# Three graph layers with their 88 groups written out in the program, in place of a loop with registers and branches

## The chip, the cores and the metric

The kernel runs on one core of one Trainium2 chip. The metric is device time in microseconds from launch to end. Three runs of the kernel before took 4095.51, 4095.98 and 4096.78 us; the median is 4095.98 us.

## The reference

The program is four blocks with a residual each, all in float32: a graph network of three layers on 1250 nodes and 20000 edges, sorted by target node; a mixture of 8 experts, two of them taken for each token; a graph attention network of two layers with four heads; and a second mixture of experts. The change lies in the first block alone. Cut to what matters, one layer of it is:

```
xl = x @ Wl[k] + bl[k]
xr = x @ Wr[k] + br[k]
ef = ea2 @ We[k]
m = leaky_relu(xl[src2] + xr[dst2] + ef, 0.2)
logit = m @ att[k]
alpha = segment_softmax(logit, dst2, n)
out = segment_sum(xl[src2] * alpha[:, None], dst2, n) + b_out[k]
x = relu(layer_norm(out + x) * gamma[k] + beta[k])
```

`src2` and `dst2` are the edges with one loop for each node. 512 features go through all of it.

## The kernel before

Each engine has its own program, and they wait for each other by semaphores that count up. The edges are placed in 88 groups of 256 slots (NSUP = 88), so that all edges of a group go to the same block of 128 target nodes; the block's number is read from a table, `nidx`. A group is two tiles of 128 edges, four groups are a batch (BAT = 4), and there are 22 batches.

For each layer k the engines run the same sequence of steps c, one group a step:

- POOL (`gathers`, lines 651 to 709) gathers the rows of `xl` for the two tiles of a group from HBM by an indirect DMA each (line 701), into a ring of 24 buffers. It waits before it until the group twelve earlier has been summed. Once in four groups it also finishes a batch's logits by a chain of small operations (lines 656 to 676), and copies the next indices (line 680).
- PE (`flow`, lines 971 to 1042) makes the preactivations of two tiles (lines 984 and 985), the weighted sum of the group eight steps earlier (LAG = 8, line 1018), and once in four steps the masked logits (lines 989 to 1000) and the maxima at the edges (line 1007).
- DVE (`flow`, lines 1437 to 1507) adds the gathered rows and takes the logits (lines 1448 and 1451), merges a group's weighted sum into its target block (`merge`, line 1485), and once in four steps runs the running maximum (`running_maxima`, lines 1459 to 1466, with the helper `split` at lines 1310 to 1316) and the exponents (lines 1472 and 1474). Within a chain it waits for its own last operation by the helper `settle` (line 118).
- ACT (`flow`, lines 778 to 826) does the exponentials and builds the weights of a group's tiles (lines 786 to 818).

Only the first 12 steps and those from step 84 on are written out. Steps 12 to 83 are a loop of six passes (LOOPS = 6) whose body holds twelve steps (SLOTS = 12). In the body every place in memory and every value that a wait looks for depends on the pass, through these two functions:

```
def lin(i, per, c):
    return c if i is None else i * per + c
def span(i, per, c, n):
    return slice(c, c + n) if i is None else bass.ds(i * per + c, n)
```

With i = None they are constants; with i the loop's register, the sequencer works them out before the instruction. `Steps.loop` does the same for `settle`. Steps 88 to 95 only finish the groups that lag. The block's number is read from `nidx` into a register in both cases (lines 977 on PE and 1478 on DVE).

After the layers come loops that are not changed: over the tiles of the first expert block (lines 747, 888, 1186 and 1743) and over its experts in the second.

Of the kernel before, what the change touches and what calls it, by code (L numbers as in the profile page):

```python
# [20 lines left out]
NSUP = (E + NT * (SUP - 1)) // SUP  # L21
# [7 lines left out]
BATCHES = NSUP // BAT  # L29
SLOTS = 12  # L30
LAG = 8
LOOPS = (NSUP - SLOTS) // SLOTS
TAIL = SLOTS * (LOOPS + 1)
HS = 257
STEPS_IN_BODY = 21
XW = D + 4
H, C = 4, 256
HC = H * C
# [56 lines left out]
# [8 lines that stand above are left out]
# [30 lines left out]
def build(nc, a, out):  # L133
    ctx = ExitStack()
    with ctx:
# [487 lines left out]
        def _(pool):  # L623
# [21 lines left out]
            F = Steps(pool, s_pool)  # L645

            def settled():
                F.settle()
                pool.sem_inc(s_pass, 1)

            def gathers(k, table):

                def finished_logits(i, b):

                    at = span(i, 2 * SLOTS, UN * b, UN)
                    pool.wait_ge(s_st, lin(i, 2 * SLOTS, COLS * k + NT + UN * (b + 1)))
                    pool.sem_inc(s_pass, 1)
                    u0 = UN * b % (2 * SLOTS)
                    for lo, hi in ((0, 3), (3, 6), (6, 8)) if u0 == 16 else ((0, 8),):
                        if u0 < 16:  # L660
                            al = XRT[:, XW * u0:XW * (u0 + UN)].rearrange("p (t d) -> p t d", d=XW)[:, :, D]
                        else:
                            region, r0 = ((XRT, XW * 16), (RW, 1536), (RB, 0))[lo // 3]
                            al = region[:, r0:r0 + XW * (hi - lo)].rearrange("p (t d) -> p t d", d=XW)[:, :, D]
                        r = Rt[:, span(i, 2 * SLOTS, UN * b + lo, hi - lo)]
                        F.step(pool.tensor_tensor(r, r, al, ALU.add))
                    settled()
                    F.step(pool.tensor_tensor(Rt[:, at], Rt[:, at], Eat[:, at], ALU.add))
                    settled()
                    F.step(pool.tensor_copy(lp[:, 0:GT], Rt[:, at]))  # L670
                    settled()
                    F.step(pool.tensor_tensor(lrest, Rt[:, at], lp[:, 0:GT], ALU.subtract))
                    settled()
                    F.step(pool.tensor_copy(lp[:, GT:2 * GT], lrest))
                    settled()
                    pool.tensor_tensor(lp[:, 2 * GT:3 * GT], lrest, lp[:, GT:2 * GT], ALU.subtract).then_inc(s_lp, 1)

                def indices(i, b, at):
                    src = slots[:, span(i, SLOTS * 2, b * UN, UN), 0:1].bitcast(I32)
                    pool.tensor_copy(idxr[:, UN * at:UN * at + UN], src.rearrange("p t c -> p (t c)")).then_inc(s_idx, 1)  # L680

                def supers(i, first, count):
                    for c in range(first, first + count):
                        b, at = c // BAT, c // BAT % 3
                        if c % BAT == 0:
                            pool.wait_ge(s_idx, lin(i, SLOTS // BAT, BATCHES * k + b + 1))
                        if i is not None or c >= SLOTS:
                            pool.wait_ge(s_pb, lin(i, SLOTS, NSUP * k + c - SLOTS + 1))
                        pool.sem_inc(s_pass, 1)
                        if c % BAT == BAT - 1 and c > BAT:  # L690
                            finished_logits(i, b - 1)
                        if c % BAT == BAT - 1 and (i is not None or b + 1 < BATCHES):
                            for used in range(c - 11, c - 7):
                                if used >= 0:
                                    pool.wait_ge(s_g[used % SLOTS], lin(i, 32, arrived(k, used)))
                            pool.sem_inc(s_pass, 1)
                            indices(i, b + 1, (at + 1) % 3)
                        for j in range(2):
                            u = 2 * c + j
                            index = idxr[:, UN * at + u % UN:UN * at + u % UN + 1]  # L700
                            pool.indirect_dma_start(ring[u % (2 * SLOTS)], None, table,  # L701
                                                    bass.IndirectOffsetOnAxis(ap=index, axis=0)).then_inc(s_g[c % SLOTS], 16)

                indices(None, 0, 0)
                supers(None, 0, SLOTS)
                with pool.Fori(0, LOOPS) as i, F.loop(i, LOOPS, 17):
                    supers(i, SLOTS, SLOTS)
                supers(None, TAIL, NSUP - TAIL)
                finished_logits(None, BATCHES - 1)

            for k in range(3):
# [46 lines left out]
        def _(act):  # L758
# [19 lines left out]
            def flow(k):  # L778
# [38 lines left out]
                        act.wait_ge(s_lt, lin(i, per, at))  # L817
                        act.copy(lpT[0:3 * GT, :], bank(7, P)[0:3 * GT, :]).then_inc(s_ltc, 1)

                for c in range(SLOTS):  # L820
                    step(None, c)
                with act.Fori(0, LOOPS) as i:
                    for c in range(SLOTS, 2 * SLOTS):
                        step(i, c)
                for c in range(TAIL, NSUP + LAG):
                    step(None, c)

            def keep_running(i, h, q, half):
# [113 lines left out]
        def _(pe):  # L942
# [28 lines left out]
            def flow(k):  # L971
# [4 lines left out]
                def preactivation(i, c):  # L976
                    n = pe.value_load(nidx[0:1, span(i, SLOTS, c, 1)], min_val=0, max_val=NT - 1)
                    for j in range(2):
                        t = 2 * c + j
                        b = bank(t % 3)  # L980
                        if t >= 3:
                            pe.wait_ge(s_zd, lin(i, 2 * SLOTS, ADDS * k + NT + t - 2))
                        for part in range(3):
                            mmul(b, onehots(i, t, 1), xr3f[:, bass.ds(n * (3 * D) + part * D, D)], start=(part == 0), stop=False)  # L984
                        mmul(b, eaT[:, span(i, SLOTS * 2 // 4 * P, t // 4 * P, P)], wez[:, t % 4, :], start=False, stop=True).then_inc(s_z, 1)  # L985

                def transposed_logits(i, b):
                    pe.wait_ge(s_lp, lin(i, SLOTS // BAT, BATCHES * k + b + 1))
                    mmul(bank(7, P)[0:3 * GT, :], lp, identb, start=True, stop=True).then_inc(s_lt, 1)
# [32 lines left out]
                def step(i, c):  # L1022
                    b = c // BAT - 1
                    if c < NSUP:
                        preactivation(i, c)
                    if c % BAT == 1 and 0 <= b < BATCHES:
                        transposed_logits(i, b)
                    if c >= LAG:
                        weighted_sum(i, c - LAG)
                    if 0 <= b < BATCHES:  # L1030
                        if c % BAT == 1:
                            masked_logits(i, b)
                        if c % BAT == 2:
                            maxima_at_edges(i, b)

                for c in range(SLOTS):
                    step(None, c)
                with pe.Fori(0, LOOPS) as i:
                    for c in range(SLOTS, 2 * SLOTS):
                        step(i, c)  # L1040
                for c in range(TAIL, NSUP + LAG):
                    step(None, c)

# [236 lines left out]
        def _(dve):  # L1281
            v = nc.vector
            S = Steps(dve, s_dve)
# [153 lines left out]
            def flow(k):  # L1437
# [51 lines left out]
                def step(i, c):  # L1489
                    b = c // BAT - 1  # L1490
                    if 0 <= b < BATCHES:
                        if c % BAT == 2:
                            running_maxima(i, b)
                        if c % BAT == 3:
                            exponents(i, b)
                    if c < NSUP:
                        logits(i, c)
                    if c >= LAG:
                        merge(i, c - LAG)

                for c in range(SLOTS):
                    step(None, c)
                with dve.Fori(0, LOOPS) as i, S.loop(i, LOOPS, STEPS_IN_BODY):
                    for c in range(SLOTS, 2 * SLOTS):
                        step(i, c)
                for c in range(TAIL, NSUP + LAG):
                    step(None, c)

            for k in range(3):
# [379 lines left out]
def arrived(k, c):  # L1889

    uses = -(-(NSUP - c % SLOTS) // SLOTS)
    return 32 * (uses * k + c // SLOTS + 1)
# [56 lines left out]
```

## Time and profile before

| | |
|---|---|
| profiled execution | 4096.9 us |
| its span, first to last instruction | 4095.0 us |
| granted TensorE clock, mean | 0.907 of full speed |
| PE busy | 3181.4 us (78%) |
| DVE busy | 2274.5 us (56%) |
| ACT busy | 1068.7 us (26%) |
| POOL busy | 968.2 us (24%) |

The three layers' passes over their groups lie at about 600 to 980, 1130 to 1520 and 1670 to 2050 us of the span. Shares of the whole span are means over stages that differ: what bounds a layer is seen in a table of its own stretch. A busy PE is modelled from pipelined matmuls and is not PE at its peak. Register, branch and semaphore instructions are carried by an engine's sequencer (a q behind the engine's name) and don't count as its busy time. "issue" as the end of an idle time means that the engine waited for nothing that the profile shows.

### The profile page before, as it was taken

To read this page: it belongs to the slowest core of one execution; us is meant where nothing else is said; L and a number is where in the kernel's file an instruction comes from. 1 tells how busy PE (TensorE), PEld (TensorE's weight loads), DVE (VectorE), ACT (ScalarE), POOL (GpSimd) and SP (SyncE) were. 2 spreads that over 40 slices of the span, in tenths; PEclk is the share of its full clock that TensorE was granted. 3 is DMA by queue.
4 is the path that set the end of the run, shared out by engine and by line. 5 is a ranking of instruction groups with operands and counts; after the bars stand their busy time and mean duration, and the time that the engine had idled before them with its cause. 6 is when DMAs were issued, how large, how long until landed. Compare 5 with 4: busy or idle time off the path is not lost.

```text
span 4095.0 us, 50568 instructions
## 1 busy us (share of the span) xinstructions
PE 3181.4 (78%) x12583; PEld 1771.1 (43%) x12584; DVE 2274.5 (56%) x5144; ACT 1068.7 (26%) x2453; POOL 968.2 (24%) x1360
## 2 busy tenths in 40 slices
PE   5205659996799977899928999996289974997998
PEld 2003325554355543455524444443166533664444
DVE  6107679997798876999750000005666237643233
ACT  0005524442033430244401111112166203650000
POOL 5770026551155521555410000001000000000000
PEclk9659979998899998999959999997699987997999
DMA  3010024442244431444338888863210111000000
GB/s 76 2 33 1 0 89 132 124 124 62 70 125 120 116 87 44 120 125 125 86 130 311 305 317 310 306 220 102 100 51 1 48 47 52 1 29 24 21 31 35
DMA packets 145422, 419.84 MB, mean 103 GB/s; under 512 B 19361, under 2 KB 24200, under 8 KB 144521
## 3 DMA queue, kind: packets, MB, share of 16 engines
q1 hardware_dynamic: 93385, 262.69, 17.4%
q0 software_dynamic: 51760, 152.37, 14.3%
q10 hardware_dynamic: 144, 3.28, 0.2%
q8 instruction: 51, 0.84, 0.1%
q14 instruction: 82, 0.67, 0.0%
HBM read 387.91 MB, written 30.19 MB: 102 GB/s over the span
## 4 chain that ended last, share of the span: by engine, by line
PE 37%; DVE 11%; issue 6%; ACT 3%; DMA 1%; POOL 1%; DVEq 0%; POOLq 0%; SPq 0%; ACTq 0%; PEldq 0%
PE PS L1152 9%; PE PS L1231 6%; PE PS L1168 5%; PE PS L1268 3%; PE PS L1275 3%; PE PS L1018 3%; DVE RO L1787 3%; ACT RB L933 2%; PE PS L1241 2%; PE PS L984 2%; DVE RB L1812 1%; DVE RO L1774 1%; DVE RO L1806 1%; PE PS L1126 1%; DVE st L1289 1%
## 5 line engine op out<-in xcount | busy, mean ns | idle before, releaser
L701 POOL DMA_INDIRECT XRT<-xl_d,idxr x423 | 418.5, 989 | 189.9 <-issue 120.8
L984 PE MATMUL PS<-XRT,RO 128*128 x1584 | 433.4, 383 | 37.3 <-DVE RW L1448 25.3
L1231 PE MATMUL PS<-RA,RB 128*128 128x257 f32 x1600 | 402.1, 396 | 59.2 <-DVE RB L1812 54.9
L1018 PE MATMUL PS<-XRT,RW 128*128 128x257 f32 x1692 | 415.1, 386 | 40.8 <-DVE RA L1485 37.5
L1231 PEld LDWEIGHTS PS<-RA,RB 128*128 128x128 f32 x1600 | 289.0, 191 | 172.0 <-DVE RB L1812 100.6
L1018 PEld LDWEIGHTS PS<-XRT,RW 128*128 128x128 f32 x1692 | 309.3, 190 | 119.3 <-issue 54.1
L1451 DVE SCALAR_TENSOR_TENSOR RW<-RW,RB 128x512 f32<-128x512 f32 x528 | 344.0, 688 | 0.0
L1448 DVE TENSOR_TENSOR RW<-PS,XRT 128x512 f32<-128x512 f32 x423 | 275.2, 685 | 17.9 <-issue 12.8
L1731 DVE TENSOR_TENSOR RA<-XRT,PS 128x512 f32<-128x512 f32 x54 | 37.1, 688 | 414.7 <-ACT XRT L870 414.7
L1485 DVE SCALAR_TENSOR_TENSOR RA<-RA,first,PS 128x514 f32 x264 | 198.0, 750 | 73.0 <-PE PS L1018 67.3
L984 PEld LDWEIGHTS PS<-XRT,RO 128*128 (+1 forms) x1584 | 146.0, 98 | 200.6 <-issue 41.9
L813 ACT ACTIVATE RW<-RW 128x128 f32<-128x128 f32 x528 | 230.4, 483 | 0.7 <-ACT RW L807 0.2
L1060 PE MATMUL PS<-RW,XRT 128*128 128x512 f32 x480 | 209.7, 599 | 0.0
L1203 PE MATMUL PS<-RW,XRT 128*128 128x512 f32 x480 | 208.0, 592 | 1.6 <-ACT XRT L775 1.6
L637 POOL DMA_INDIRECT slots_d<-RO x160 | 191.6, 1197 | 61.0 <-issue 43.7
L985 PE MATMUL PS<-RW 128*128 128x512 bf16 x528 | 201.8, 382 | 0.0
L1152 PE MATMUL PS<-RW,XRT 128*128 128x512 f32 x448 | 199.4, 599 | 0.7 <-ACT XRT L864 0.7
L933 ACT ACTIVATE RB<-XRT,al 128x384 f32<-128x384 f32 (+1 forms) x240 | 156.0, 650 | 151.1 <-PE PS L1231 151.1
L807 ACT ACTIVATE RW<-cf,slots 128x128 f32<-128x128 f32 x528 | 182.4, 392 | 33.4 <-ACT RW L798 16.6
L1168 PE MATMUL PS<-XRT 128*128 128x512 f32 x432 | 190.0, 592 | 0.7 <-ACT XRT L875 0.7
L1152 PE MATMUL PS<-RA,XRT 128*128 128x512 f32 x416 | 182.9, 592 | 0.7 <-ACT XRT L864 0.7
L958 PE MATMUL PS<-cf,RA 128*128 128x128 f32 x240 | 52.6, 378 | 168.1 <-DVE RA L1305 119.8
(313 smaller groups left out, 4570.9 us busy)
## 6 DMA issues: line engine op xcount, KB each, us to landing
XRT<-in_L_ffn_w_down SPq DMA_DIRECT2D x27, 2048.0 KB, 12.2
RW<-in_L_ffn_w_gate SPq DMA_DIRECT2D x14, 2048.0 KB, 8.5
RW<-in_L_ffn_w_up SPq DMA_DIRECT2D x14, 2048.0 KB, 13.2
RA<-in_L_ffn_w_gate SPq DMA_DIRECT2D x13, 2048.0 KB, 8.8
RA<-in_L_ffn_w_up SPq DMA_DIRECT2D x13, 2048.0 KB, 13.6
XRT<-m_d SPq DMA_DIRECT2D x16, 640.0 KB, 9.0
RW<-in_L_ffn_W SPq DMA_DIRECT2D x16, 512.0 KB, 4.5
xl_d<-RA SPq DMA_DIRECT2D x6, 1290.0 KB, 6.3
```

The lines of the kernel that those rows point to most:

```text
L701: pool.indirect_dma_start(ring[u % (2 * SLOTS)], None, table, bass.IndirectOffsetOnAxis(ap=index, axis=0)).then_inc(s_g[c % SLOTS], 16)
L813: last = act.activation(wring[:, t % 4, :], wring[:, t % 4, :], ACT.Relu, scale=Wn[:, span(i, 2 * SLOTS, t, 1)], bias=Wt[:, span(i, 2 * SL ...
L933: act.activation(wts[c % 3][:, 0:w], srow[h][:, t0:t0 + w], ACT.Exp, bias=al2[:, 3, h, n:n + 1]).then_inc(s_ee, 1)
L984: mmul(b, onehots(i, t, 1), xr3f[:, bass.ds(n * (3 * D) + part * D, D)], start=(part == 0), stop=False)
L1018: last = mmul(bank(5 + half, HS), wring[:, t % 4, :], ring[t % (2 * SLOTS)][:, HS * half:HS * half + HS], start=(j == 0), stop=(j == 1))
L1060: last = mmul(bank(2 * (n % 2) + side), xT[:, c, n * P:n * P + P], w[:, c, :], start=(c == 0), stop=(c == KC - 1))
L1152: last = mmul(bank(2 * h + side), xgT[:, u, c, :], wt[:, c, 512 * h:512 * h + 512], start=(c == 0), stop=(c == KC - 1))
L1168: last = mmul(bank(7), hidT[:, c, :], wd[u][:, c, :], start=(c == 0), stop=(c == HB0 - 1))
L1203: last = mmul(bank(2 * (n % 2) + side), xTg[:, c, n * P:n * P + P], w[:, c, 512 * side:512 * side + 512], start=(c == 0), stop=(c == kc - 1))
L1231: last = mmul(bank(4 * (g % 2) + j, C + 1), wts[c % 3][:, j * P:j * P + P], hx4[:, s, h, :], start=(s == 0), stop=(s == NT - 1))
L1448: v.tensor_tensor(zr[:, j, :], bank((2 * c + j) % 3), ring[(2 * c + j) % (2 * SLOTS)][:, 0:D], ALU.add).then_inc(s_zd, 1)
L1451: v.scalar_tensor_tensor(zr[:, j, :], zr[:, j, :], 0.0, att, ALU.max, ALU.mult, accum_out=Rt[:, span(i, 2 * SLOTS, 2 * c + j, 1)]).then_in ...
```

## The change

On POOL, ACT, PE and DVE the loop of a layer goes; its steps are written out with i = None, as the first and the last were. The functions of a step stay as they are. Two constants and the count of DVE's steps in the body, which only the loop needed, go too. Shown are all four engines.

```diff
-LOOPS = (NSUP - SLOTS) // SLOTS
-TAIL = SLOTS * (LOOPS + 1)
 HS = 257
-STEPS_IN_BODY = 21
...
                 indices(None, 0, 0)
-                supers(None, 0, SLOTS)
-                with pool.Fori(0, LOOPS) as i, F.loop(i, LOOPS, 17):
-                    supers(i, SLOTS, SLOTS)
-                supers(None, TAIL, NSUP - TAIL)
+                supers(None, 0, NSUP)
                 finished_logits(None, BATCHES - 1)
...
-                for c in range(SLOTS):
-                    step(None, c)
-                with act.Fori(0, LOOPS) as i:
-                    for c in range(SLOTS, 2 * SLOTS):
-                        step(i, c)
-                for c in range(TAIL, NSUP + LAG):
+                for c in range(NSUP + LAG):
                     step(None, c)
...
-                with pe.Fori(0, LOOPS) as i:
-                    for c in range(SLOTS, 2 * SLOTS):
-                        step(i, c)
-                for c in range(TAIL, NSUP + LAG):
+                for c in range(NSUP + LAG):
                     step(None, c)
...
-                with dve.Fori(0, LOOPS) as i, S.loop(i, LOOPS, STEPS_IN_BODY):
-                    for c in range(SLOTS, 2 * SLOTS):
-                        step(i, c)
-                for c in range(TAIL, NSUP + LAG):
+                for c in range(NSUP + LAG):
                     step(None, c)
```

## Rows read from the trace of the kernel before

**Rows 1.** The page: its span, and the chain that ended last, by engine.
```profile
span 4095.0 us, 50568 instructions
PE 37%; DVE 11%; issue 6%; ACT 3%; DMA 1%; POOL 1%; DVEq 0%; POOLq 0%; SPq 0%; ACTq 0%; PEldq 0%
```

**Rows 2.** View of line 1485, merges 4 to 76 of each layer (ns; first, last start).
```profile
L1485 DVE SCALAR_TENSOR_TENSOR RA<-RA,first,PS x73: 749/750/753, 633.3 to 938.0; 128x514 f32 x73
...
L1485 DVE SCALAR_TENSOR_TENSOR RA<-RA,first,PS x73: 750/750/751, 1160.7 to 1481.1; 128x514 f32 x73
...
L1485 DVE SCALAR_TENSOR_TENSOR RA<-RA,first,PS x73: 749/750/753, 1704.5 to 2009.7; 128x514 f32 x73
```

**Rows 3.** The same line, five merges: behind the loop, twice; at a layer's start, twice.
```profile
L1485 DVE SCALAR_TENSOR_TENSOR RA<-RA,first,PS x5: 744/750/751, 938.0 to 953.9; 128x514 f32 x5
...
L1485 DVE SCALAR_TENSOR_TENSOR RA<-RA,first,PS x5: 743/749/751, 2009.7 to 2025.7; 128x514 f32 x5
...
L1485 DVE SCALAR_TENSOR_TENSOR RA<-RA,first,PS x5: 745/750/751, 616.9 to 633.3; 128x514 f32 x5
...
L1485 DVE SCALAR_TENSOR_TENSOR RA<-RA,first,PS x5: 747/750/751, 1688.2 to 1704.5; 128x514 f32 x5
```

**Rows 4.** Table by stretch, layer 2: us; busy PE, PEld, DVE, ACT, POOL; PEclk; DMA.
```profile
1704.48:2006.64 302.16, 291.99 (x1517) 177.83 (x1515) 278.45 (x677) 125.05 (x374) 178.02 (x275) 1.00 0.47 125
...
1688.16:1701.12 12.96, 12.96 (x73) 7.84 (x71) 12.19 (x30) 5.07 (x17) 9.10 (x13) 1.00 0.58 155
...
2009.73:2022.77 13.04, 12.45 (x68) 7.48 (x66) 12.28 (x34) 5.26 (x18) 2.07 (x3) 1.00 0.17 42
```

**Rows 5.** Timeline of DVE in layer 0's loop: start, us, instruction [idle before].
```profile
924.94 0.75 DVE L1485 SCALAR_TENSOR_TENSOR RA<-RA,first,PS 128x514 f32 x1 [0.34 <-PE PS L1018]
...
927.55 0.23 DVE L1461 TENSOR_TENSOR_SCAN RW<-first,RW  x1 [0.31 <-DVE RW L1459]
927.94 0.18 DVE L1310 TENSOR_SCALAR RW<-RW 128x4 bf16 x1 [0.16 <-DVE RW L1461]
...
928.91 1.29 DVE L1448 TENSOR_TENSOR RW<-PS,RW 128x512 f32<-128x512 f32 x2
```

**Rows 6.** The same timeline behind the loop, where the steps are written out.
```profile
941.77 0.75 DVE L1485 SCALAR_TENSOR_TENSOR RA<-RA,first,PS 128x514 f32 x1 [0.23 <-PE PS L1018]
...
943.99 0.23 DVE L1461 TENSOR_TENSOR_SCAN RW<-first,RW 128x8 f32<-128x8 f32 x1
...
945.04 1.28 DVE L1448 TENSOR_TENSOR RW<-PS,XRT 128x512 f32<-128x512 f32 x2
```

**Rows 7.** Views of lines 118 and 1459, layer 2's loop: the sequencer's instructions.
```profile
L118 DVEq ALU_OP  x102: 40/40/40, 1710.7 to 2003.3; - x102
...
L1459 DVEq FUSED_REGOPS  x36: 87/91/94, 1708.7 to 1998.0; - x36
```

**Rows 8.** Layer 1: timeline of DVE behind a branch; its waits in the loop.
```profile
1266.25 1.29 DVE L1448 TENSOR_TENSOR RW<-PS,XRT 128x512 f32<-128x512 f32 x2 [2.47 <-issue]
...
DVE RW L1448 <- issue: 12.8, 5, 2.7
```

**Rows 9.** DMA view: packets, MB, share of an instruction queue; loops of layers 0, 1.
```profile
q14 instruction: 6, 0.05, 0.0%
...
q14 instruction: 31, 0.25, 0.2%
```

**Rows 10.** DMA view and waits, 3440 to 3720 us (written-out graph-attention code).
```profile
q8 instruction: 8, 0.13, 0.2%
...
PEld PS L1231 <- issue: 6.5, 10, 0.9
```

**Rows 11.** Waits in layer 2's loop, POOL: us in total, times, longest.
```profile
POOL RW L666 <- DVE RW L1451: 38.7, 17, 2.5
...
POOL XRT L701 <- PE PS L1018: 17.2, 13, 1.5
```

**Rows 12.** Table by stretch, first expert block's loop (columns as in rows 4).
```profile
2270.00:2700.00 430.00, 430.00 (x1182) 203.09 (x1181) 40.60 (x59) 52.78 (x100) 22.06 (x38) 1.00 0.83 310
```

More of the change, by code:

```diff
@@ L1034, in step @@
                             maxima_at_edges(i, b)
-                for c in range(SLOTS):
-                    step(None, c)
-                with pe.Fori(0, LOOPS) as i:
-                    for c in range(SLOTS, 2 * SLOTS):
-                        step(i, c)
-                for c in range(TAIL, NSUP + LAG):
+                for c in range(NSUP + LAG):
                     step(None, c)
@@ L1499, in step @@
                         merge(i, c - LAG)
-                for c in range(SLOTS):
-                    step(None, c)
-                with dve.Fori(0, LOOPS) as i, S.loop(i, LOOPS, STEPS_IN_BODY):
-                    for c in range(SLOTS, 2 * SLOTS):
-                        step(i, c)
-                for c in range(TAIL, NSUP + LAG):
+                for c in range(NSUP + LAG):
                     step(None, c)
```

## The prediction, made before the changed kernel was run

> **What bounds the kernel now.** I read the page first: one core, span 4095.0 us, and the chain that ended last lies on PE for 37% and on DVE for 11% [rows 1]. That is a mean over many stages, so I then took only what the change touches: the three layers' passes over 88 groups. Line 1485, the merge, runs once for each group, in order, and its start times are a clock for the pass. Its view by line shows how long the 72 groups laid in the loop take: 633.3 to 938.0, 1160.7 to 1481.1 and 1704.5 to 2009.7, that is 304.7, 320.4 and 305.2 us, together 930.3 us [rows 2]. (73 starts are 72 distances. The merges of 4 to 75 stand eight steps behind, so from merge 4 to merge 76 the steps are exactly those of the loop's body.)
>
> The same view of the groups that are written out already gives the pace without a loop: after the loop, four steps with the full work of a loop step take 15.9 and 16.0 us (938.0 to 953.9, 2009.7 to 2025.7) [rows 3]. In the loop four take 304.7 / 18 = 16.93, 17.80 and 16.96 us. The reader is to see two things there: a pass is slower by about one microsecond in four groups inside the loop, and layer 1 is slower by another 15 us than its two twins, which do the same.
>
> The table by stretch says who is the bound at each pace. In the loop of layer 2 PE is busy for 291.99 of 302.16 us and DVE for 278.45. In the first three steps of layer 2, written out, PE is busy for 12.96 of 12.96 us, at a granted clock of 1.00; after the loop it has 12.45 of 13.04, with a few matmul records missing [rows 4]. So written-out steps are bound by PE alone, and the loop adds stalls on top of it.
>
> **What the change removes, part by part.**
>
> *The registers in DVE's chain.* Every fourth step DVE runs the running maximum: two reductions, a scan and five tiny operations that wait for each other. In the loop the merge before it starts at 924.94 and the next 512-wide addition at 928.91: 3.97 us. The scan sits idle for 0.31 us before it, the operation at line 1310 for 0.16 [rows 5]. Written out, the same stretch runs from 941.77 to 945.04: 3.27 us, and the view puts no idle time before either [rows 6]. The difference of 0.70 us in four groups is what the sequencer does between a wait and the operation behind it: a register operation of 40 ns for the wait's threshold (line 118, 102 times in layer 2) and 87 to 94 ns for a moving address (line 1459) [rows 7]. They are serial because each stands behind the wait of the one before. The rest of the 16.95 - 15.95 = 1.0 us is spread over the other steps.
>
> *The branches.* In layer 1 the first addition behind the backward branch starts after 2.47 us of idle time, which nothing but issue ended, and the waits list 12.8 us in five such cases, longest 2.7 [rows 8]. Five is the number of times that the body is repeated after its first pass (LOOPS is 6). The instruction queue explains it: 31 fetches in layer 1's loop, against 6 in layer 0's [rows 9]. Layer 1's body lies so that DVE must fetch its code again in every pass. With no branch this is gone: 12.8 of the 15.4 us that layer 1 has over its twins.
>
> *PE, ACT, POOL.* Their registers go as well. I cost that at nothing by itself: PE is already back to back in the written-out steps, and DVE's and PE's gains can't be added. POOL is covered: in layer 2 it waits 38.7 us for DVE's logits before the line 666 and 17.2 us for PE before its gathers [rows 11], some 56 us in 302, or 3.1 us in four groups. A faster pace takes about 1.0 us of that away, and the cover holds. What remains is not touched: the value loads of `nidx` (lines 977 and 1478) stay, since the target block is still read from a register.
>
> *What is added.* 88 groups written out for each layer on four engines, in place of 28 (12 ahead of the loop, 12 in its body, 4 behind it): more code to fetch in a straight line. The nearest rows from both sides: below, nothing (a layer's first steps and the tails are written out and PE shows no gap in them [rows 4]); above, 0.9 us for each fetch, the longest issue wait of PE in the graph-attention stage of 3440 to 3720, where 8 blocks of PE's code arrive and the ten waits at line 1231 together are 6.5 us [rows 10]. I take nothing: those are waits of the weight load, which runs beside the matmul ahead of it, and the pace in rows 3 is measured over straight code, to which the start of layer 2 is nearest, since all engines work in it.
>
> **The sum.** 3 x 18 x 15.95 = 861.3 us in place of 930.3: 69.0 us less. The four steps at a layer's start take 16.4 and 16.3 us (616.9 to 633.3, 1688.2 to 1704.5) [rows 3]; their last one goes into the loop; of the 0.4 us over 15.95 I take 0.3 as the price of that entry, 0.9 in all. The profiled execution took 4096.9 us (1.9 around its span), so 4096.9 - 69.0 - 0.9 = 4027.0. The median of the runs shown is 0.9 lower than that execution, which is inside what I can resolve; I keep 4027. What is late next is PE: its four-group work of about 15.95 us at full clock is the floor, and no further shortening of DVE's chain would show.
>
> For the ends: at 15.9 us the layers take 858.6 and the time is 4024. If the straight pace were that of a layer's start, 16.4 with its loop entry, they take 885.6 and the time is 4096.9 - 44.7 = 4052.
>
> **The rivals.**
>
> *Another limit in the middle of a layer* (0.14, 4052). At a layer's start and end the gathers are ahead or finished, so no row shows a full written-out step with all five engines in their steady state. If POOL's chain of logits or the gathers set the pace there, it would be between 16.0 and 16.4; for it speaks that the starts take 16.3 to 16.4. Against it: in that very stretch PE is busy for all of 12.96 us [rows 4], with POOL gathering; and POOL has its 3.1 us of slack [rows 11].
>
> *Only the branch stalls go* (0.05, 4081). If the chain's waits cost the same with constants, layers 0 and 2 stay and layer 1 falls to its twins: 4096.9 - 15.4 = 4081.5. Against it stand rows 5 and 6, the same instructions at the two paces.
>
> *Straight code stalls at each block* (0.05, the slower side). The mechanism: DVE reaches the end of the code that it holds and waits for the next block as it did behind layer 1's branch. Layer 1's loop fetched 31 times in six passes, five in twelve groups [rows 9]; at that density 72 groups are 30 blocks, 90 in three layers, and at 2.47 us each [rows 8] that is 222 us: 4027 + 222 = 4249. It decides from 69.9 / 90 = 0.78 us a block upward. Against it: of the five fetches in a pass of layer 1 only the one behind the branch stalled DVE (five waits in the whole loop), and PE crosses 8 blocks in rows 10 with no wait over 0.9 us. So the block after the next is on its way before it is needed.
>
> *A later loop lands badly* (0.04, 4054). The longer code moves every later block boundary on PE, DVE, ACT and POOL. The loop of the first expert stage (lines 1186 and 1743) is bound by PE: 430.00 of 430.00 us busy in the stretch shown [rows 12]. If it were cut as layer 1's body is now, its 11 backward branches would cost 11 x 2.47 = 27 us: 4054. Against it: its body is two tiles, with 59 DVE rows in ten passes [rows 12], where the layer's body has 677 in six [rows 4]; so small a body spans few blocks however it lies.
>
> The Trainium skill, "Runtime: NRT & Kernel Launch", section "Instruction fetch mechanics", has the rule behind the last two: an engine prefetches in sequence only, the next block while it runs the current one, and a taken branch to code outside the blocks held must wait for a fetch. By that rule alone the big body would stall in every layer; the trace agrees for layer 1 and not for layer 0, with its 6 fetches [rows 9]. By the rule a straight pass never stalls, which is my forecast; a small loop that straddles a boundary would be the fourth rival's 4054.
>
> **How the numbers follow.** The forecast has 0.72, with 4020 to 4036 as its own range; the others 0.14, 0.05, 0.05 and 0.04 as given. A change under 0.2% (8 us) can't be told from none here. Faster takes the forecast, the first two rivals and the last: 0.95; of the straight-code rival I give 0.01 to prices that just cancel the gain and 0.04 to slower. The range of 8 in 10 begins at 4019, a few us under the low end of the sum (4024), for what later stages may do when they start at other times, and ends at 4053 to hold the middle-of-layer case.
>
> **What would show it.** Right: the merges 4 to 76 take about 287 us in each layer, all three alike; PE is busy without a gap through the layer; the 2.47 us wait at line 1448 is gone; the idle before the scan is under 0.1 us; q14 and q8 fetch in a straight layer at an even pace, and no wait of PE or DVE begins at one. The stages behind the layers have the same lengths as now. Wrong: a layer of over 295 us with waits at POOL's line 676 or at the gathers (the first rival); issue waits on DVE or PE at regular distances (the third); or a first expert stage that is longer than before (the fourth).

## The result, and the profile after

The changed kernel takes 4035.34 us (median of four runs, 4032.53 to 4038.45), the kernel before 4096.38 (4095.51 to 4097.0). The ratio is 0.985, with a 95% interval of 0.9836 to 0.9864: 61 us, or 1.5%, faster. The profiled execution took 4032.5 us at a granted clock of 0.907, its span 4030.7. Against the profiled execution of before that is 64.3 us of span, and I account for those first.

Lines have moved: 1485 is now 1469, 1448 is 1432, 1459 and 1461 are 1443 and 1445, 984 is 973, 1018 is 1007, 666 is 663 and 701 is 698. Line 984 is now the second matmul of the mask (995 before). In the experiments the lines shift again; the merge is always the line with 73 entries.

The span by the page of the changed kernel; against [rows 1] it counts some 6500 instructions fewer:

```profile
span 4030.7 us, 44017 instructions
```

The view of the merge line, merges 4 to 76 of each layer, answers to [rows 2] (durations in ns, then first and last start):

```profile
L1469 DVE SCALAR_TENSOR_TENSOR RA<-RA,first,PS x73: 741/749/752, 632.9 to 923.3; 128x514 f32 x73
...
L1469 DVE SCALAR_TENSOR_TENSOR RA<-RA,first,PS x73: 741/748/752, 1144.7 to 1435.5; 128x514 f32 x73
...
L1469 DVE SCALAR_TENSOR_TENSOR RA<-RA,first,PS x73: 740/749/752, 1656.8 to 1947.3; 128x514 f32 x73
```

They take 290.44, 290.78 and 290.44 us (the unrounded stretches stand in the next table), 871.7 together in place of 930.3: 58.6 of the 64.3 us. Layer 1 has become like its twins. The other 5.7 us lie between the same merges outside: 0.5 ahead of layer 0, 1.3 from layer 0's merge 76 to layer 1's merge 4, 2.1 from layer 1 to layer 2, 1.9 behind. What made them shorter was not traced.

The table by stretch for the same three stretches (columns as in [rows 4]) shows which engine is the bound now:

```profile
632.87:923.31 290.44, 287.96 (x1505) 181.20 (x1530) 275.40 (x687) 119.64 (x378) 180.57 (x283) 1.00 0.49 132
1144.70:1435.48 290.78, 288.31 (x1507) 181.24 (x1532) 275.13 (x685) 119.92 (x378) 181.45 (x285) 1.00 0.50 132
1656.82:1947.26 290.44, 287.96 (x1505) 181.22 (x1530) 275.57 (x686) 119.77 (x378) 180.77 (x283) 1.00 0.50 132
```

PE is busy for 99.1% of each stretch, in place of 96.6% in layer 2's loop [rows 4]. PE's true share is higher still: the trace lacks some records of its matmuls (of line 983, in layer 0, it has 36 weight loads and 28 matmuls; the rows stand with the last experiment). DVE is idle for 15 to 16 us of a layer.

DVE's timeline in the middle of layer 0 answers to [rows 5, 6]:

```profile
797.99 0.75 DVE L1469 SCALAR_TENSOR_TENSOR RA<-RA,first,PS 128x514 f32 x1 [0.20 <-PE PS L1007]
...
800.21 0.23 DVE L1445 TENSOR_TENSOR_SCAN RW<-first,RW 128x8 f32<-128x8 f32 x1
...
801.26 1.28 DVE L1432 TENSOR_TENSOR RW<-PS,XRT 128x512 f32<-128x512 f32 x2
```

From the merge to the next addition it is 3.27 us, as behind the loop before, and nothing is idle ahead of the scan.

The waits in layer 1 (us in total, times, longest), against [rows 8] and, for POOL, layer 2's in [rows 11]:

```profile
POOL RW L663 <- DVE RW L1435: 24.0, 18, 1.5
POOL XRT L698 <- PE PS L1007: 19.6, 12, 2.0
...
POOL RW L698 <- PE PS L1007: 12.2, 6, 2.0
...
PE PS L984 <- issue: 1.3, 8, 0.2
...
DVE RW L1432 <- issue: 0.4, 1, 0.4
```

The five waits of 2.5 to 2.7 us behind the branch are gone; one of 0.4 us is left. POOL still waits for others for 55.8 us, so its cover held. (The prediction's 56 us left out the third of these rows, which was 9.2 us in layer 2 before; with it layer 2 had 65.1 us, and has 53.4 in the changed kernel.) The DMA view of the same stretch, against [rows 9, 10]:

```profile
q8 instruction: 14, 0.23, 0.3%
q14 instruction: 19, 0.16, 0.2%
```

The straight layer fetches 33 times, and no wait of PE or DVE for issue is longer than 0.4 us.

### The profile page after: what moved, and what is told of

The parts are those of the page before. It is cut to its first block, busy times and chain, and to the rows that moved or that the text cites. A ratio compares the mean times of both kernels' runs of the same rounds, so it can differ in the third digit from the quotient of the medians.

```text
span 4030.7 us, 44017 instructions
## 1 busy us (share of the span) xinstructions
PE 3145.7 (78%) x12459; PEld 1772.3 (44%) x12583; DVE 2256.1 (56%) x5144; ACT 1046.9 (26%) x2453; POOL 973.5 (24%) x1360
## 4 chain that ended last, share of the span: by engine, by line
PE 40%; DVE 10%; issue 5%; ACT 3%; DMA 1%; POOL 1%; DVEq 0%; POOLq 0%; SPq 0%; PEldq 0%; ACTq 0%
PE PS L1136 9%; PE PS L1215 6%; PE PS L1152 5%; PE PS L1007 4%; PE PS L1252 3%; PE PS L1259 3%; DVE RO L1766 3%; PE PS L973 3%; ACT RB L922 2%; PE PS L1225 2%; DVE RB L1791 1%; DVE RO L1753 1%; DVE RO L1785 1%; PE PS L974 1%; PE PS L1110 1%
## 5 line engine op out<-in xcount | busy, mean ns | idle before, releaser
L973 PE MATMUL PS<-XRT,RO 128*128 x1518 | 419.7, 383 | 25.4 <-DVE RW L1432 9.8
L1432 DVE TENSOR_TENSOR RW<-PS,XRT 128x512 f32<-128x512 f32 x423 | 281.2, 686 | 12.8 <-PE PS L974 0.5
L973 PEld LDWEIGHTS PS<-XRT,RO 128*128 128x128 bf16 x1584 | 144.1, 98 | 182.8 <-issue 21.4
## 6 DMA issues: line engine op xcount, KB each, us to landing
RW<-in_L_ffn_w_up SPq DMA_DIRECT2D x14, 2048.0 KB, 13.3
```

The lines of the kernel that those rows point to most:

```text
L1432: v.tensor_tensor(zr[:, j, :], bank((2 * c + j) % 3), ring[(2 * c + j) % (2 * SLOTS)][:, 0:D], ALU.add).then_inc(s_zd, 1)
```

## The experiments

Theory A was the prediction's: the gain is DVE's register work plus layer 1's fetches behind its branch, and PE's own work is the floor. The rivals named in the expectations: the loops of PE and POOL cost as much (B), one loop that is left keeps the whole pace down (C), a branch costs something in every layer (D), straight code stalls (E), layer 1 was slow for another reason (F), DVE's chain or POOL sets the new pace (G), taking PE work away makes a wait ahead of narrow matmuls grow (H). Numbers for a layer are merges 4 to 76, as in [rows 2]. In the runs of the first four experiments the kernel before had a median of 4098.37 us, in the other ones 4098.39.

**The changed kernel again** (no edit).

> The changed kernel once more, for a second profile of it. All theories: 4032 to 4039 us, as in its four runs. In those runs the time is 4032.5 and 4033.4 with a mean granted clock of 0.907 and 0.906, and 4037.3 and 4038.5 with 0.904. If this profile is one of the second kind, the layers should take the same 290.4 us from merge 4 to merge 76, and the 5 us should lie in a later stage where the clock rises later.

4035.63 us, ratio 0.9843 (0.9826 to 0.9859). The three layers take 290.44, 290.78 and 290.44 again. This profile is 3.4 us longer in span, and that arises between 325 and 372 us, in the counting stage ahead of the layers, which the change doesn't touch, and not in a later stage as expected. The granted clock of that stretch is 0.94 in this profile and 1.00 in the first. So the 6 us over which the changed kernel's runs spread are no matter of the layers.

**Only DVE written out.**

```diff
-                for c in range(SLOTS):
-                    step(None, c)
-                with dve.Fori(0, LOOPS) as i, S.loop(i, LOOPS, STEPS_IN_BODY):
-                    for c in range(SLOTS, 2 * SLOTS):
-                        step(i, c)
-                for c in range(TAIL, NSUP + LAG):
+                for c in range(NSUP + LAG):
                     step(None, c)
```

> Only DVE's steps are written out; PE, ACT and POOL keep their loops. Theory A (DVE's register work in its chain, and in layer 1 the fetch behind DVE's branch, were the whole price; PE is the floor of the new pace): most of the gain comes with this alone, 4033 to 4048 us, and layer 1 as long as its twins. Rival B (the loop costs on PE's or POOL's side as much): under half of the gain, above 4065. Rival C (each engine's loop stalls all others, so one loop left keeps the old pace): 4085 to 4096.

4042.46 us, ratio 0.9858 (0.9841 to 0.9874). Layers 0 and 1 by the view of the merge line (layer 2 takes 292.5 us):

```profile
L1485 DVE SCALAR_TENSOR_TENSOR RA<-RA,first,PS x73: 741/749/751, 635.8 to 928.7; 128x514 f32 x73
...
L1485 DVE SCALAR_TENSOR_TENSOR RA<-RA,first,PS x73: 741/746/752, 1150.3 to 1443.5; 128x514 f32 x73
```

That is all of the gain but 2.3 us a layer, with PE, ACT and POOL still in their loops. C falls, and of B 7 us are left. Its timeline in layer 0 shows the chain at the short length at once, 786.04 to 789.33:

```profile
786.04 0.75 DVE L1485 SCALAR_TENSOR_TENSOR RA<-RA,first,PS 128x514 f32 x1 [0.23 <-PE PS L1018]
...
789.33 1.28 DVE L1448 TENSOR_TENSOR RW<-PS,XRT 128x512 f32<-128x512 f32 x2
```

The 2.3 us a layer come once in a pass and not in every group. PE's matmul at line 989 runs once in four groups and so marks PE's pace: in layer 0 it is 16.13 or 16.14 us in two of three such groups, as in the changed kernel, and about 16.5 in the one after a pass has begun (702.70 after 686.18). The waits of the layer list six of PE's weight load, which lie 48.8 us apart, one in each pass:

```profile
670.05 0.23 PE L989 MATMUL PS<-cb,RW 128*24 128x128 bf16 x1
...
686.18 0.23 PE L989 MATMUL PS<-cb,RW 128*24 128x128 bf16 x1
...
702.70 0.23 PE L989 MATMUL PS<-cb,RW 128*24 128x128 bf16 x1
```

```profile
PEld PS L984 <- issue: 1.9, 6, 0.4
```

So PE's registers cost nothing that shows in the other groups. What holds PE up once in a pass was not traced.

**The other three written out, DVE in its loop** (the same edit on POOL, ACT and PE).

> PE, ACT and POOL are written out; DVE keeps its loop, with its code in front of layer 1's loop 18 instructions shorter. Theory A: hardly any gain, 4085 to 4097 us (layers 0 and 2 at 16.9 us for four groups; layer 1's stall stays or goes with where its body lies). Rival B: 4050 to 4075. Rival C: 4085 to 4097 too, so it is the run with DVE alone written out that parts A from C.

4099.3 us, ratio 0.9999 (0.9989 to 1.0008): nothing. Layers 0 and 2 take 304.4 and 305.3 us, layer 1 takes 323.1, and its wait behind the branch is there as before:

```profile
L1472 DVE SCALAR_TENSOR_TENSOR RA<-RA,first,PS x73: 749/750/753, 1162.9 to 1486.0; 128x514 f32 x73
```

```profile
DVE RW L1435 <- issue: 12.4, 5, 2.6
```

So the two parts don't add: the other engines' loops cost 7 us once DVE is free of its own, and nothing while it isn't. That is what a cover looks like when it is tested from both sides.

**Registers without a branch.** The six passes stand one behind the other on all four engines, but each still takes its pass number from a register, loaded from a small table. Shown is DVE, against the kernel before; the table, the helper `one_pass` and the other three engines are left out.

```diff
...
-                with dve.Fori(0, LOOPS) as i, S.loop(i, LOOPS, STEPS_IN_BODY):
-                    for c in range(SLOTS, 2 * SLOTS):
-                        step(i, c)
+                for p in range(LOOPS):
+                    i = dve.value_load(passes[0:1, p:p + 1], min_val=0, max_val=LOOPS - 1)
+                    with S.one_pass(i, p, STEPS_IN_BODY):
+                        for c in range(SLOTS, 2 * SLOTS):
+                            step(i, c)
...
```

> All four engines have their passes one after the other in the program, with no branch back, but the pass number is loaded from a table into a register and every address and wait value is still worked out from it. Theory A (registers cost the 0.8 us in the maximum's chain, the branch only costs the fetch in layer 1): layers 0 and 2 as before, 16.9 us for four groups, layer 1 like its twins: 4079 to 4087 us. Rival D (the branches cost in every layer, registers are hidden): 4033 to 4045. Rival E (straight code stalls at block boundaries; the code here is a third longer on DVE than in the changed kernel): above 4097.

4085.18 us, ratio 0.9963 (0.9949 to 0.9977). The layers take 306.3, 307.1 and 307.4 us; the first two:

```profile
L1502 DVE SCALAR_TENSOR_TENSOR RA<-RA,first,PS x73: 749/750/753, 635.8 to 942.1; 128x514 f32 x73
...
L1502 DVE SCALAR_TENSOR_TENSOR RA<-RA,first,PS x73: 749/750/752, 1164.5 to 1471.6; 128x514 f32 x73
```

Layer 1 lost 13.3 us and is like its twins; layers 0 and 2 gained nothing (they are 1.6 and 2.1 us longer, which I didn't follow up; the loads of the pass number are new in them). Against the changed kernel, which differs from this one by the registers, the layers are 49.1 us longer (920.8 against 871.7). The DMA view of layer 1 has 31 fetches on q14, as many as the loop had [rows 9], and its longest issue wait on DVE is 0.5 us:

```profile
q14 instruction: 31, 0.25, 0.3%
```

q14 carries the code of ACT and POOL too: with DVE in its loop and the others written out, layer 0 fetches 12 times on it in place of 6. So the 31 here are not all DVE's, as most of the loop's 31 were. But code that comes in a straight line, on all engines, holds DVE up for no more than 0.5 us at once, where a branch back cost 2.5. D and E fall. Which part of the registers' work costs the more, the waits' thresholds or the moving addresses, no run here separates.

**The loops moved in the program.** Both kernels are the one before, with semaphore counts that nobody waits for ahead of a layer's loop on DVE; they only move where the body lies. The counts stand at the start of a layer's part on DVE, where it waits for weights.

```diff
...
+        s_pad = sem("s_pad")
...
             for k in range(3):
+                for _ in range((0, 46, 0)[k]):
+                    dve.sem_inc(s_pad, 1)
...
```

> The kernel before, with 46 idle semaphore counts put ahead of layer 1 on DVE, while it waits for weights. Theory A: the 2.47 us behind the branch goes and layer 1 takes about 305 us from merge 4 to merge 76: 4079 to 4086 us, and q14 fetches some 6 blocks in that stretch in place of 31. Rival F (layer 1 is slow for another reason: its data, its semaphores' values): unchanged, 4094 to 4100.

4081.68 us, ratio 0.9962 (0.9948 to 0.9976). Layer 1, with its fetches by the DMA view:

```profile
L1486 DVE SCALAR_TENSOR_TENSOR RA<-RA,first,PS x73: 749/751/753, 1163.0 to 1469.2; 128x514 f32 x73
```

```profile
q14 instruction: 5, 0.04, 0.0%
```

46 instructions ahead of the loop take 14.2 us out of layer 1 (320.3 to 306.1) and 16.7 out of the kernel; layers 0 and 2 take 304.8 and 306.1. With counts of 34, 92 and 90 every layer's body is put as layer 1's was:

> The kernel before with 34, 92 and 90 such counts ahead of layers 0, 1 and 2, which place all three bodies over four blocks. Theory A: layers 0 and 2 become as slow as layer 1, 15.4 us more each: 4122 to 4132 us, and about 31 fetches in each layer's loop. Rival F: 4094 to 4102.

4131.47 us, ratio 1.008 (1.0063 to 1.0097): slower, with layers of 321.3, 319.1 and 324.1 us. Layer 0, its fetches and its wait:

```profile
L1486 DVE SCALAR_TENSOR_TENSOR RA<-RA,first,PS x73: 749/750/753, 636.2 to 957.5; 128x514 f32 x73
```

```profile
q14 instruction: 31, 0.25, 0.3%
```

```profile
DVE RW L1449 <- issue: 12.8, 5, 2.7
```

The five waits are those of [rows 8] to the tenth, in a layer that never had them. F falls: with its body moved, layer 1 is as long as layer 2 of the same kernel, so where the body lies is layer 1's excess.

**Two parts of the target rows on PE** (the changed kernel; PE leaves out the smallest of three bf16 parts of the target rows, so the outputs are less exact).

```diff
-                        for part in range(3):
+                        for part in range(2):
```

> The changed kernel without the third bfloat16 part of the target rows in PE's preactivation (line 973 runs two of three parts): a less exact sum, and 8 matmuls of 0.2155 us less in four groups. Theory A (PE is the floor at 16.13 us): four groups fall by up to 1.72 us, until DVE is the bound; DVE is busy 274.9 of 290 us, 15.3 us in four groups, so 15.3 to 15.6, and the time is 3990 to 4008. Rival G (DVE's chain or POOL's logits set the 16.13): 4030 to 4039, unchanged.

4004.89 us, ratio 0.9773 (0.9756 to 0.9789). The layers take 280.2, 280.9 and 281.0 us. The table by stretch for layer 0:

```profile
635.30:915.40 280.10, 265.50 (x1360) 164.22 (x1386) 270.72 (x685) 119.61 (x378) 186.91 (x283) 1.00 0.51 137
```

With 22 us less on PE the layer is 10 us shorter, and then DVE is the busiest, with 270.72 of 280.10 us. So in the changed kernel PE held the pace, with DVE's limit 10 us behind it, and POOL did not stop this pace either. G falls.

**One matmul for the mask** (the changed kernel; the mask is added by one matmul with (eye - 1) x BIG, and the second one goes; slots without an edge are no longer kept out of the running maximum).

```diff
-    cb[:, P:2 * P] = np.eye(P) * BIG
+    cb[:, P:2 * P] = (np.eye(P) - 1.0) * BIG
...
-                        mmul(to, negbig, onesb.unsqueeze(1).to_broadcast([P, 4, P]), start=False, stop=False)
```

> The changed kernel with the mask of the logits made by one matmul in place of two: the constant matrix holds minus a large number off the diagonal and zero on it, so the matmul of lines 984 goes (2 x 512 columns in four groups). An empty slot is then not masked from the running maximum; the maximum only scales the exponentials. Theory A: 0.43 us less in four groups, 54 times, 23 us: 4008 to 4018 us. Rival G: unchanged, 4030 to 4039. Rival H (the wait ahead of the narrow matmuls of line 989 grows by what is saved): 4025 to 4035.

4022.97 us, ratio 0.9819 (0.9803 to 0.9836). Its four runs, 4019.4 to 4025.2, lie below all eight of the changed kernel, though the intervals of the two ratios overlap. The table by stretch for layer 0:

```profile
632.60:917.80 285.20, 281.75 (x1468) 177.25 (x1494) 274.37 (x686) 119.67 (x378) 180.10 (x283) 1.00 0.51 135
```

The layers take 285.3, 285.6 and 285.1 us, 0.29 us less in four groups. Two matmuls went in four groups, each worth 0.21 us by PE's timeline of the changed kernel (the one that stays starts at 797.67, the one that went at 797.88). Of the 0.43 us a third is missing, and the time lies between the ranges that were expected under A and under H. The two timelines show whether it is lost in this place. First the changed kernel, then this one:

```profile
797.67 0.38 PE L983 MATMUL PS<-RO,cb 128*128 128x512 bf16 x1
797.88 0.38 PE L984 MATMUL PS<-cb 128*128 128x512 bf16 x1
798.19 0.39 PE L989 MATMUL PS<-RW,cb 24*128 24x128 bf16 x4
798.75 0.38 PE L984 MATMUL PS<-cb 128*128 128x512 bf16 x1 [0.16 <-issue]
799.06 0.39 PE L989 MATMUL PS<-RW,cb 24*128 24x128 bf16 x4
```

```profile
794.60 0.38 PE L983 MATMUL PS<-RO,cb 128*128 128x512 bf16 x1
794.91 0.39 PE L988 MATMUL PS<-RW,cb 24*128 24x128 bf16 x4
795.56 0.39 PE L988 MATMUL PS<-RW,cb 24*128 24x128 bf16 x4 [0.26 <-issue]
```

It is not. From the first matmul of the mask to the first narrow ones it is 0.31 us in place of 0.52, and from there to the next narrow ones 0.65 in place of 0.87, so both matmuls are gone with all of their time. The idle times of 0.16 and 0.26 us in these rows are no waits: each stands where the record of a matmul of line 983 is missing, whose weight load is in the trace. Layer 0 of the changed kernel has eight matmuls of that line fewer than weight loads, and eight such idle times, which are all that PE has there:

```profile
L983 PEld LDWEIGHTS PS<-RO,cb x36: 95/95/96, 636.1 to 911.5; 128*128 128x128 bf16 x36
L983 PE MATMUL PS<-RO,cb x28: 377/378/390, 636.3 to 911.5; 128*128 128x512 bf16 x28
```

So H falls. The missing time turns up later in the four groups, at the weighted sum: by PE's timeline its step takes 2.10 us from line 974 on (801.07 to 803.17), where the changed kernel takes 1.95 (804.57 to 806.52). The waits of the weight loads there, in layer 0 of the changed kernel and of this one:

```profile
PEld PS L1007 <- issue: 0.2, 1, 0.2
```

```profile
PEld PS L1006 <- issue: 9.7, 36, 0.6
```

Most of these 9.7 us lie beside a matmul that still runs. In that step DVE's merge of the group before ends at 801.21, and PE's sum starts at 801.35, so DVE is near to setting the pace there; that it ended the wait is likely and not shown. The 0.9 to 2.3 us by which the ends of the layers (merges 76 to 87) are longer stay open. It is the fastest version here that keeps all three parts of the target rows.

## Why the prediction was right, and which term was off

**The mechanism was right.** The registers in DVE's chain were costed at 0.70 us in four groups, from [rows 5, 6]. Both ends of that chain are in the timelines above, 3.27 to 3.29 us in place of 3.97, so the sequencer's work in it went as forecast. With DVE alone written out, the layers are 878.5 us, against 917.0 in the first of the moved kernels, in which no layer's branch stalls: 38.5 us, and 54 x 0.70 is 37.8. That these two agree so well is partly luck. What ended the gain in that run is PE, at its 16.13 us; where PE has less to do (two parts of the target rows), DVE without its loop reaches 15.56. That suggests that DVE's registers cost more than the 0.70 us of this chain, and that the change took what PE's floor left of it; no run has DVE's loop together with the smaller work of PE.

**The branches** were costed at what layer 1 has over its twins, 15.4 us, of which 12.8 are waits. Moving the body took 14.2 us out, and putting it badly in all three layers added 16.6 and 18.8 us to the others. The waits at the branch are five times 2.5 us; the last few us per layer are beside them, and I did not trace them.

**PE, ACT and POOL** were costed at nothing by themselves. Shown by the kernel in which only they are written out (0.9999); their 7 us come only after DVE's, and by PE's pace they come once in a pass and are not the price of registers in every group.

**The term that was mis-sized is the pace**, 15.95 us for four groups. It is 16.13 (290.44 / 18). Two stretches of the changed kernel show why: four steps in the middle of layer 0, and the four behind merge 76, which are the stretch of [rows 3]:

```profile
L1469 DVE SCALAR_TENSOR_TENSOR RA<-RA,first,PS x5: 743/750/750, 778.1 to 794.2; 128x514 f32 x5
...
L1469 DVE SCALAR_TENSOR_TENSOR RA<-RA,first,PS x5: 743/749/751, 923.3 to 939.2; 128x514 f32 x5
```

The end is as short in the changed kernel as it was before. The prediction called these "four steps with the full work of a loop step", and that failed: merge 80 falls in step 88, which makes no preactivations and no logits any more, and that step takes 3.08 us, where the step in its place in mid-layer takes 3.25:

```profile
936.16 0.74 DVE L1469 SCALAR_TENSOR_TENSOR RA<-RA,first,PS 128x514 f32 x1
939.24 0.75 DVE L1469 SCALAR_TENSOR_TENSOR RA<-RA,first,PS 128x514 f32 x1 [2.33 <-PE PS L1007]
```

```profile
790.97 0.74 DVE L1469 SCALAR_TENSOR_TENSOR RA<-RA,first,PS 128x514 f32 x1
...
794.22 0.75 DVE L1469 SCALAR_TENSOR_TENSOR RA<-RA,first,PS 128x514 f32 x1
```

That is 0.17 of the 0.20 us by which the end's four steps are shorter (15.93 against 16.13). Over 54 times four groups, the 0.18 us between 15.95 and 16.13 are 10 us: 871.7 in place of 861.3. I had read a pace at an edge, without going through which of its steps still did all of their work. PE's own rows in layer 1 say that 16.13 is its floor: with 290.78 us of layer its costliest group sat idle for 1.2 us (last columns: busy, mean ns, idle before):

```profile
L973 PE MATMUL PS<-XRT,RO 128*128 x416 | 113.7, 379 | 1.2
```

**The loop entry**, 0.9 us, was not there to gain: merges 0 to 4 still take 16.3 us in layers 0 and 1 and 16.7 in layer 2 (616.6 to 632.9 in layer 0). Nor were the 5.7 us outside the passes in the sum. Of the profiled execution's 5.5 us over the forecast, 10.4 are the pace and 0.9 the entry, less those 5.7. So the total is nearer than its main term by luck: an unforeseen gain outside the passes makes up for half of the error inside them.

**The rivals.** *Another limit in the middle of a layer* gave a pace between 16.0 and 16.4, and the pace came out there, so its number was nearer than mine for the layers. Its mechanism fell: neither POOL nor the gathers set it, since less work on PE alone sped the layer up by 10 us. *Only the branch stalls go* (4081) is nearly what moving layer 1's body gives by itself (4081.68), so it was the right price of that part, and not of the change. *Straight code stalls at each block* is refuted by 33 fetches in layer 1 with no issue wait of over 0.4 us on DVE, PE or its weight loads. There was a truth in it, but in another place: with the branches kept, 34 to 92 instructions ahead of each loop are enough to make the kernel 33 us slower. *A later loop lands badly* did not happen: the first expert stage's branch view before and after (first to last of 11) is 438.3 us both times.

```profile
L1186 PEldq COMPARE_BRANCH  x11: 76/208/208, 2260.6 to 2698.9; - x11
```

```profile
L1170 PEldq COMPARE_BRANCH  x11: 76/208/225, 2198.5 to 2636.8; - x11
```

## What to carry to other kernels

Where a loop's body is a chain of small operations that wait for each other, price each register-valued wait and address at its row in the sequencer (40 to 94 ns here) and see whether the chain's engine has that much room; the other engines' registers cost nothing while it hasn't. When one of several like loops is slower, look at its instruction fetches for each pass before anything else: moving it by a few dozen instructions may be the cheapest change there is. When a pace is read from the steps at the edge of a loop, list for each of them what it no longer does. And before an idle time of PE is called a wait, count the matmuls of the line against its weight loads: a missing record looks like one.

## What the runs showed of the hardware

A register loaded from a table instead of counted by the loop didn't lessen what the waits and addresses that hang on it cost: layers 0 and 2 took 306.3 and 307.4 us with no branch in them.
